# Rates, masks, stores and gathers of the residual at other places in a two-layer kernel

## What was changed

The rates are computed before the sequence lengths are waited for, with the second copy of picked weights in the middle of their polynomial, and their inputs are issued earlier on ScalarE's queue. The masks of groups 4 to 15 are made by GpSimd, and those of groups 2 and 3 later on VectorE; GpSimd's gathers of session weights are spread between its other work, and the hi part of B moves behind the GELUs. The residual stores move from SyncE's queue to ScalarE's, each right after the block's last hi part. On GpSimd's queue the first residual gather goes ahead of the first row gather and the second one behind the third row gather. In the last stage one split goes ahead of an addition.

```diff
@@ -410,15 +411,6 @@
                 sp.dma_start(u[:, g % 2].rearrange("p k h b -> p k (h b)"),
                              x_steps[g].rearrange("(k p) h b -> p k (h b)", p=P)).then_inc(s_xt[g], 16)
 
-            def store_result(g):
-
-                for i in range(KC):
-                    wait_result(sp, g, i)
-                for a in range(NA):
-                    tok = slice(CPA * BPT * g, CPA * BPT * (g + 1))
-                    sp.dma_start(x1_rows[a, :, tok].rearrange("(k p) n -> p k n", p=P),
-                                 u[:, g % 2, :, CPA * a:CPA * (a + 1), :].rearrange("p k h b -> p k (h b)")).then_inc(s_res[g], 16)
-
             load_steps(0)
             for i in range(2 * GPT, 3 * GPT):
                 sp.dma_start(x_sb[:, i, :], xg[i]).then_inc(s_x[i], 16)
@@ -427,9 +419,7 @@
                 sp.dma_start(x_sb[:, i, :], xg[i]).then_inc(s_x[i], 16)
             sp.dma_start(up_sb[:, :, :], up.rearrange("h d m -> (h d) m").rearrange("(j p) m -> p j m", p=P)).then_inc(s_l1, 16)
             sp.dma_start(down_sb[:, :, :], down.rearrange("h m d -> m h d")).then_inc(s_l1, 16)
-            store_result(0)
             load_steps(2)
-            store_result(1)
             load_steps(3)
             sp.wait_ge(s_z0, 2)
             sp.dma_start(k_rev[:, :, T:KLEN], zeros[:, :, :]).then_inc(s_kr, 16)
@@ -457,8 +447,6 @@
             sp.wait_ge(s_hd, 2 * NG)
             load_toeplitz(2)
             load_toeplitz(3)
-            store_result(2)
-            store_result(3)
             store_rows(0)
             store_rows(1)
             store_rows(2)
@@ -551,15 +539,32 @@
                 b = slice(BPT * g, BPT * (g + 1))
                 nc.gpsimd.tensor_tensor(u_lo[:, i, :, b], u[:, g % 2, i], u_hi[:, i, :, b], ALU.subtract).then_inc(s_ul, 1)
 
-            for i in range(2 * NA, NG):
+            def later_mask(n):
+                pool.wait_ge(s_ct, n - 3)
+                nc.gpsimd.tensor_scalar(tmask[:, n % 4, :], t_row[:, :], seq_col[:, n:n + 1], None, ALU.is_lt).then_inc(s_tm, 1)
+
+            for i in range(4, 8):
+                session_weights(i)
+            kernel_phases()
+            kernel_poles()
+            for n in range(4, 6):
+                later_mask(n)
+            for i in range(8, 10):
+                session_weights(i)
+            for n in range(6, 8):
+                later_mask(n)
+            for i in range(10, 12):
+                session_weights(i)
+            kernel_gain()
+            for i in range(12, NG):
                 session_weights(i)
             nc.gpsimd.memset(zeros[:, :, :], 0.0).then_inc(s_z0, 1)
-            kernel_phases()
-            kernel_poles()
-            kernel_gain()
             for g in range(NT):
                 for i in range(KC - (g == NT - 1)):
                     result_lo(g, i)
+                    if g < 2 and i == 2:
+                        for n in range(4 * g + 8, 4 * g + 12):
+                            later_mask(n)
 
             pool.wait_ge(s_yrow, 1)
 
@@ -588,11 +593,11 @@
                         out=out_rows, out_offset=bass.IndirectOffsetOnAxis(ap=orow_sb[:, a, j:j + 1], axis=0),
                         in_=ot(a, j), in_offset=None).then_inc(s_out, 16)
 
+            gather_x1(0)
             gather(0)
-            gather_x1(0)
             gather(1)
+            gather(2)
             gather_x1(1)
-            gather(2)
             gather(3)
             for a in range(NA):
                 put_rows(a)
@@ -603,11 +608,11 @@
             act.dma_start(w_tab[:, :, :], w_sess.rearrange("(k e) c h -> (e c) k h", k=2)).then_inc(s_tab, 16)
             act.dma_start(sid_e[:, :], sess_row.broadcast_to([NS, B])).then_inc(s_bs, 16)
             act.dma_start(bs_sb[:, :], b_sess).then_inc(s_bs, 16)
+            act.dma_start(kz[:, 0:NST], bass.AP(tensor=log_a_re.tensor, offset=0, ap=[[0, 2], [NST, C], [1, NST]])).then_inc(s_kin, 16)
+            act.dma_start(kz[:, NST:NST + 1], bass.AP(tensor=log_dt.tensor, offset=0, ap=[[0, 2], [1, C], [1, 1]])).then_inc(s_kin, 16)
             act.dma_start(b2_col[:, :], bass.AP(tensor=b2.tensor, offset=0, ap=[[0, BPG], [1, C], [1, 1]])).then_inc(s_b2, 16)
             for i in range(2):
                 act.dma_start(w2_sb[HID * i:HID * (i + 1), :], w2).then_inc(s_w2, 16)
-            act.dma_start(kz[:, 0:NST], bass.AP(tensor=log_a_re.tensor, offset=0, ap=[[0, 2], [NST, C], [1, NST]])).then_inc(s_kin, 16)
-            act.dma_start(kz[:, NST:NST + 1], bass.AP(tensor=log_dt.tensor, offset=0, ap=[[0, 2], [1, C], [1, 1]])).then_inc(s_kin, 16)
 
             def gelu(m, r):
 
@@ -641,6 +646,13 @@
 
                 wait_result(act, g, i)
                 nc.scalar.copy(u_hi[:, i, :, BPT * g:BPT * (g + 1)], u[:, g % 2, i]).then_inc(s_uf, 1)
+
+            def store_result(g):
+
+                for a in range(NA):
+                    tok = slice(CPA * BPT * g, CPA * BPT * (g + 1))
+                    act.dma_start(x1_rows[a, :, tok].rearrange("(k p) n -> p k n", p=P),
+                                  u[:, g % 2, :, CPA * a:CPA * (a + 1), :].rearrange("p k h b -> p k (h b)")).then_inc(s_res[g], 16)
 
             def kernel_hi():
 
@@ -669,11 +681,11 @@
                 cond_hi(n)
             act.wait_ge(s_wb, 32)
             nc.scalar.copy(wb_hi[:, :, :], wb_t).then_inc(s_wh, 1)
-            nc.scalar.copy(b_hi[:, :], b_t).then_inc(s_wh, 1)
             for r in range(4):
                 gelu(2, r)
             for n in range(2, 4):
                 cond_hi(n)
+            nc.scalar.copy(b_hi[:, :], b_t).then_inc(s_wh, 1)
             kernel_turns()
             for g in range(NT - 1):
                 m = 2 * g + 2
@@ -700,10 +712,12 @@
                     for r in range(4):
                         gelu(m + 2, r)
                 result_hi(g, KC - 1)
+                store_result(g)
             spread(NT - 1)
             turned_hi(NT - 1)
             for i in range(KC):
                 result_hi(NT - 1, i)
+            store_result(NT - 1)
             act.wait_ge(s_l1, 48)
             act.wait_ge(s_tu, NG)
             nc.scalar.copy(up_hi, up_sb[:, :, :]).then_inc(s_uph, 1)
@@ -764,11 +778,8 @@
                 V.tensor_copy(w_raw[:, 2 * i:2 * i + 2, :], bank[5 + i][:, 2 * HID * i:2 * HID * (i + 1)].rearrange("p (n h) -> p n h", h=HID)
                               ).then_inc((s_wa, s_wm)[i], (1, 2)[i])
 
-            picked_weights(0)
-            dve.wait_ge(s_bm, 1)
-            V.tensor_copy(bias_h[:, :], bank[4][:, 0:B // 2]).then_inc(s_bh, 1)
-
-            def exp_small(dst_p, dst_scale, z, tmp_k, tmp_r):
+
+            def exp_range(dst_p, dst_scale, z, tmp_k, tmp_r):
 
                 link(V.tensor_scalar(tmp_k, z, LOG2E, ROUND, ALU.mult, ALU.add))
                 link(V.tensor_scalar(tmp_k, tmp_k, ROUND, -126.0, ALU.subtract, ALU.max))
@@ -776,14 +787,20 @@
                 link(V.scalar_tensor_tensor(tmp_r, tmp_k, -LN2_LO, tmp_r, ALU.mult, ALU.add))
                 V.tensor_scalar(dst_scale, tmp_k, 127.0, 2.0 ** 23, ALU.add, ALU.mult)
                 link(V.tensor_scalar(dst_p, tmp_r, EXP_COEFFS[0], None, ALU.mult))
-                for c in EXP_COEFFS[1:]:
+
+            def exp_steps(dst_p, tmp_r, coeffs):
+
+                for c in coeffs:
                     link(V.scalar_tensor_tensor(dst_p, dst_p, c, tmp_r, ALU.add, ALU.mult))
 
             N1 = NST + 1
 
             def kernel_rates():
                 dve.wait_ge(s_kin, 48)
-                exp_small(ks[:, 2, 0:N1], ksc[:, 0:N1], kz[:, :], ks[:, 0, 0:N1], ks[:, 1, 0:N1])
+                exp_range(ks[:, 2, 0:N1], ksc[:, 0:N1], kz[:, :], ks[:, 0, 0:N1], ks[:, 1, 0:N1])
+                exp_steps(ks[:, 2, 0:N1], ks[:, 1, 0:N1], EXP_COEFFS[1:4])
+                picked_weights(1)
+                exp_steps(ks[:, 2, 0:N1], ks[:, 1, 0:N1], EXP_COEFFS[4:])
                 link(V.scalar_tensor_tensor(ke[:, :], ks[:, 2, 0:N1], 1.0, ksc[:, 0:N1].bitcast(F32), ALU.add, ALU.mult))
                 dt = ke[:, NST:N1]
                 for i, v in enumerate((1.0, float(NJ))):
@@ -818,6 +835,8 @@
                 dve.wait_ge(s_hu, n + 1)
                 if n >= 2:
                     dve.wait_ge(s_tu, n - 1)
+                if n >= 4:
+                    dve.wait_ge(s_tm, n - 3)
                 V.scalar_tensor_tensor(c_t[:, n % 2, :], cond_banks(n // 2)[n % 2][:, :], b2_col[:, 0:1], tmask[:, n % 4, :],
                                        ALU.add, ALU.mult).then_inc(s_ct, 1)
 
@@ -953,16 +972,16 @@
                     last = V.tensor_scalar(orow_sb[:, a, :], perm_sb[:, :], float(T * a), None, ALU.add)
                 last.then_inc(s_yrow, 1)
 
+            picked_weights(0)
+            dve.wait_ge(s_bm, 1)
+            V.tensor_copy(bias_h[:, :], bank[4][:, 0:B // 2]).then_inc(s_bh, 1)
+            kernel_rates()
             dve.wait_ge(s_seq, 16)
             link(V.tensor_tensor(seq_part[:, :, :], seq_sb[:, :].rearrange("p (n b) -> p n b", b=BPG),
```

(13 more changed lines are left out.)

## The program it belongs to

```python
def cond0(x):                                  # x [64, 32, 512]
    h = gelu(einsum('bct,bch->bht', x * cmask, W_sess[session]) + b_sess[session])
    return (einsum('bht,hs->bst', h, W2) + b2) * (t < seq_len)
def ffn0(c):                                   # c [64 * 32, 512]
    w = softmax of the two largest of c @ W_router.T, else 0
    return c @ W_base.T + b_base + 2 * einsum('ter,te,eor->to', c @ A.T, w, B)
def cond1(u):                                  # causal convolution over 512 steps
    dtA = (-exp(log_A_real) + 1j * A_imag) * exp(log_dt)
    K = 2 * real(sum_n Cs * exp(dtA * l)),  Cs = C * (exp(dtA) - 1) / A
    return (conv(u * mask, K) + u * mask * D) * mask
def ffn1(y):                                   # 16 heads of 32 features, M = 128
    return unpermute(gelu(y[:, perm] @ up) @ down)
x = x + ffn0(cond0(x));  x = x + ffn1(cond1(x))
```

## Where the time went without the edit

| what | us |
|---|---|
| time, median of 3 runs | 191.19 (188.83 to 192.32) |
| the profiled execution's own time | 189.43 |
| its span in the trace | 187.5 |
| TensorE busy | 162.5 (87%) |
| VectorE busy | 127.8 (68%) |
| ScalarE busy | 81.4 (43%) |
| GpSimd busy | 74.0 (39%) |
| TensorE busy from 38.0 to 116.0 us | 76.7 of 78.0 |
| TensorE busy from 8.0 to 38.0 us | 22.0 of 30.0 |
| mean granted TensorE clock from 12.0 to 16.6 us | 0.63 of full speed |
| ScalarE busy from 160.0 to 180.0 us | 16.5 of 20.0 |

### Its profile

The page is one execution under the profiler, slowest core; times in us unless marked ns, Lnnn a source line. Parts: engine busy times, 40 slices in busy tenths (PEclk is TensorE's granted clock), DMA queues, the critical chain, the costliest instruction groups (busy, mean ns, idle before and its releaser), DMA issues.

```text
span 187.5 us, 4189 instructions
## 1 busy us (share of the span) xinstructions
PE 162.5 (87%) x1649; PEld 85.8 (46%) x1660; DVE 127.8 (68%) x329; ACT 81.4 (43%) x118; POOL 74.0 (39%) x106
## 2 busy tenths in 40 slices
PE   7946869699999999999999999899889989799720
PEld 2512544146545455446348445899756442112100
DVE  5579979839978799997465733544573687888510
ACT  0437945656062642522453014100056448899900
POOL 3477882746120043200063007002777762286430
PEclk9978999999999999999999999999999999999995
DMA  3999998000066000651189999995899999078760
GB/s 97 258 328 323 376 372 194 2 0 0 3 224 225 5 0 0 224 200 34 14 245 343 349 348 350 367 383 201 276 310 344 400 410 374 21 183 349 302 280 8
DMA packets 32179, 40.90 MB, mean 218 GB/s; under 512 B 6592, under 2 KB 24160, under 8 KB 32160
## 3 DMA queue, kind: packets, MB, share of 16 engines
q1 hardware_dynamic: 27464, 27.55, 45.4%
q0 software_dynamic: 3968, 12.98, 18.7%
q10 hardware_dynamic: 728, 0.10, 0.3%
HBM read 27.96 MB, written 12.66 MB: 217 GB/s over the span
## 4 chain that ended last, share of the span: by engine, by line
PE 42%; DMA 19%; DVE 18%; ACT 9%; issue 6%; SPq 2%; ACTq 1%; POOL 1%; DVEq 0%; POOLq 0%
PE duo L1186 16%; DMA y_rows<-wb 6%; PE duo L1195 5%; DMA ph<-y_rows,yrow_sb 4%; PE duo L1365 4%; ACT hid L715 4%; DMA seq_sb<-in_seq_len 3%; DMA y_rows<-c_hi 3%; PE duo L1344 3%; DVE tmask L814 3%; ACT hid L617 3%; DMA toep<-y_rows,yrow_sb 2%; PE duo L1148 2%; PE duo L1163 2%; PE duo L1139 2%
## 5 line engine op out<-in xcount | busy, mean ns | idle before, releaser
L715 ACT ACTIVATE hid<-duo 128x1024 f32<-128x1024 f32 x32 | 31.0, 1021 | 29.1 <-PE duo L1365 28.2
L1186 PE MATMUL duo<-c_hi,wb 128*128 128x512 f16 x128 | 41.6, 379 | 0.6
L552 POOL TENSOR_TENSOR u_lo<-u,u_hi 128x512 bf16<-128x512 f32 x15 | 17.2, 1163 | 59.1 <-ACT u_hi L643 59.1
L617 ACT ACTIVATE hid<-duo,bias_h 128x512 f32<-128x512 f32 x32 | 19.6, 691 | 19.8 <-PE duo L1127 19.8
L1186 PE MATMUL duo<-c_lo,wb 128*128 128x512 bf16 x53 | 20.1, 379 | 0.0
L1186 PEld LDWEIGHTS duo<-c_hi,wb 128*128 128x128 f16 (+1 forms) x128 | 12.5, 98 | 16.5 <-issue 3.4
L940 DVE SCALAR_TENSOR_TENSOR u<-duo,bb_col,u 128x512 f32<-128x512 f32 x16 | 11.4, 745 | 9.8 <-PE duo L1195 9.7
L1376 PE MATMUL duo<-hid,down_sb 128*32 128x512 f32 x128 | 17.0, 605 | 1.0 <-ACT hid L715 1.0
L1365 PE MATMUL duo<-tmask,c_t 32*128 32x512 f16 (+1 forms) x192 | 13.2, 377 | 4.5 <-DVE tmask L1080 2.6
L643 ACT CAST u_hi<-u 128x512 f16<-128x512 f32 x16 | 9.7, 624 | 14.5 <-DVE u L940 14.4
L484 POOL DMA_INDIRECT w_raw<-in_w_sess,row_w x12 | 11.6, 968 | 7.8 <-DVE row_w L753 4.4
(11 more groups left out here) (208 smaller groups left out, 306.0 us busy)
## 6 DMA issues: line engine op xcount, KB each, us to landing
x_sb<-in_x SPq DMA_DIRECT2D x16, 256.0 KB, 6.1
u<-in_x_steps SPq DMA_DIRECT2D x4, 1024.0 KB, 5.3
x_rows<-u SPq DMA_DIRECT2D x8, 512.0 KB, 5.3
x_sb<-k_rev SPq DMA_DIRECT2D x16, 256.0 KB, 5.7
toep<-k_rev SPq DMA_DIRECT2D x8, 256.0 KB, 5.0
y_rows<-c_hi SPq DMA_DIRECT2D x4, 512.0 KB, 8.3
toep<-in_w_base_t SPq DMA_DIRECT2D x1, 1024.0 KB, 8.1
ph<-k_rev SPq DMA_DIRECT2D x4, 256.0 KB, 6.0
```

The source lines that it names most:

```text
L552: nc.gpsimd.tensor_tensor(u_lo[:, i, :, b], u[:, g % 2, i], u_hi[:, i, :, b], ALU.subtract).then_inc(s_ul, 1)
L617: nc.scalar.activation(hid0[:, (4 * m + r) % 8, :], cond_banks(m)[r][:, :], ACT.Gelu, bias=bias_h[:, 4 * m + r:4 * m + r + 1]).then_inc(s_ ...
L715: nc.scalar.activation(hid1[:, 2 * v % 8:2 * v % 8 + 2, :], ps_u(v)[:, :, :], ACT.Gelu).then_inc(s_ug, 1)
L1186: mm(acc[:, :], w[:, k, P * i:P * (i + 1)], c[:, g % 2, k, :], start=(k == 0 and w is wb_hi and c is c0_hi), stop=False, skip_group_check= ...
```

## On the chip

The edit cost 2.6% of the run time.

| | before | changed |
|---|---|---|
| median, us | 190.59 (188.83 to 192.32, 4 runs) | 194.68 (194.47 to 195.43, 4 runs) |
| profiled execution's own time, us | 189.43 | 195.43 |
| its span, us | 187.5 | 193.6 |
| TensorE busy, us | 162.5 | 163.6 |
| VectorE busy, us | 127.8 | 128.5 |

The ratio is 1.0265 (95% interval 1.0216 to 1.0314): the change made the kernel slower. The forecast was 187.9 us and faster.

The account below looks back on a forecast made before the run. It took TensorE to bound the kernel from 38 to 116 us, with only the start and the tail able to move the end: 191.2 - 2.0 (start) - 1.3 (later waits) = 187.9 us, range 185.3 to 190.6.

Parts of the forecast that it names:

- 3.3 us were forecast: Whole kernel: 2.0 us saved at the start plus 1.3 us at TensorE's two later waits in the tail.
- the issues of the first residual gather: Tail, GpSimd's queue: four added issues, 5.1 us, ahead of the first row gather, were to fit in 13.9 us idle.
- TensorE's first wait: Tail: first of three waits for split heads, 2.6 us together; forecast unchanged, give or take 1 us.
- its strongest way to the other side: Tail: last residual store lands near 128 us, row gather starts at 133, TensorE waits 2.8 us more; 193.0 us.
- next to nothing: From 38 to 116 us, TensorE-bound: later masks on GpSimd and stores from another queue, given no saving.
- The start: Up to the first routing step: 0.7 us from earlier rates plus 1.3 us from masks leaving VectorE, together 2.0 us.
- 0.4 us of delay: Start, VectorE: second copy of picked weights some 0.4 us later, first masked tile about 1 us earlier.
- 1.3 us for four masks: Ahead of the first routing step at 28.23: four masks from 26.09 on leave VectorE, saving 1.3 us.
- The later waits: Tail: TensorE's second and third waits for split heads removed by the later second residual gather and earlier split, 1.3 us.

## Afterwards

### Why the prediction was wrong

**The main cause.** The kernel is slower because the first gather of residual rows now stands ahead of the first gather of convolution rows on GpSimd's queue. This exchange alone, made in the kernel before, took it from 189.67 to 196.87 us (ratio 1.037, 1.029 to 1.045). Undone alone in the changed kernel, it brought 188.23 us (ratio to before 0.995, 0.990 to 1.000) where the full change measured 194.68 (ratio 1.0265, 1.0216 to 1.0314). With the pair put back, all the rest of the change is worth 1.4 us by the medians, which the interval does not set clearly apart from nothing, where 3.3 us were forecast.

**How it costs 6.1 us.** That is the distance of the two profiled executions (spans of 193.6 and 187.5 us); the medians are 4.1 us apart, since the profiled execution was 1.2 us faster than the median before (189.43 against 190.59) and 0.8 us slower than it after (195.43 against 194.68). The sum runs along the traces. The first residual gather may only start when the last residual store has landed, at 127.50 us, since it reads what that store writes. Its four issues end at 133.06, so the first row gather goes out at 133.36 instead of 130.25: 3.1 us. Its transfer then takes 7.71 us instead of 4.68, with the megabyte of the residual gathers issued ahead of it and the next row store beside it, while the DMA engines were busy throughout (a share of 1.04 from 136 to 142 us): 3.0 us. How much of this is the gathers' and how much the store's no run separates. The first up products start 6.13 us late (142.39 against 136.26). TensorE has nothing else in its program order, so it stood for 7.07 us (1.16 before), and the granted clock was 0.50 from 142 to 145 us; 12 up products took 1.47 us instead of 0.83, and from the first to the fifth unit's up products it took 16.31 us instead of 15.34: 1.0 us. From the fifth to the ninth unit 1.0 us came back (8.27 instead of 9.30 us); the later second residual gather and the earlier split both bear on this stretch, and no run separates them. 6.13 + 0.97 - 1.03 = 6.07, and the last output row was sent 6.08 us later (186.25 against 180.17).

**The step that failed: the issues of the first residual gather, 5.1 us ahead of the first row gather, "can be issued while GpSimd now idles 13.9 us", and TensorE's first wait was put down as unchanged, give or take 1 us.** The idle time was read as free time. It was not free for this work: the gather depends on a store that lands at 127.5 us, 2 us before the row store that GpSimd was waiting for (129.5). Of 13.9 us idle only those last 2 us could be used, against 5.1 us of issues. The time of issue of a gather is not enough; one has to ask when its input is there. The forecast named this case as its strongest way to the other side, with the store near 128 us and the row gather at 133 us, which is just what the trace shows. But it took this for the less likely case, and priced it at 2.8 us more waiting and 193.0 us, still within 2%: the transfer behind the residual's (3.0 us) and the stretch at half clock (1.0 us) were left out of it. TensorE's wait grew by 5.9 us.

**The store's queue: given no price, and none shows.** The forecast took the move of the stores to another queue as worth next to nothing. With the stores back on SyncE's queue the kernel took 195.58 us, and the last store landed at 127.81 instead of 127.50 us. Both have the residual gather first; with the row gather first the queues were not compared, nor what the eight issues cost ScalarE itself (0.37 to 1.47 us each). The Trainium skill, in "DMA: Bandwidth & Descriptors", section "Issuing engines are not separate DMA queues", says that DMAs started by different engines "run on the same 16 DMA engines and interleave"; the two landing times, 0.3 us apart, agree.

**The start: 2.0 us were forecast, 1.0 to 1.7 us came, and nearly all of it was given back.** The rates in the idle time worked as said: they began at 9.09 instead of 12.61 us, and the second copy of weights was not delayed at all, where 0.4 us of delay was expected. But in this profile the first masked tile came only 0.6 us earlier, since it now waited 1.28 us for its products: the first two products' stages ran in the same place as before. Of the 1.3 us for four masks taken from VectorE, the two masks made later took part back, one of them 1.01 us long beside GpSimd instead of about 0.35. By the turn of the first block's routed rows 0.96 us was won (36.50 against 37.46).

Another profile of the same start came out better. With only the pair of gathers put back, the program is the same up to there, but the rates' input landed sooner: the rates began at 8.43 us, the second copy came at 10.66 us, and TensorE waited 1.08 us for it instead of 2.38. Its granted clock stayed at 1.00 from 12 to 14 us (0.55 in the kernel before, 0.60 in the changed one), the first masked tile came at 13.85 us and the turn at 35.78 us, 1.7 us sooner than before the change. The run with masks 4 to 15 back on VectorE too shows this better start as well (rates from 8.41 us), the run with the stores back on SyncE's queue the other one (from 9.39 us, turn at 36.44). So what the start brought went with the landing of that input.

Then the gain was lost. At the same turn of the second block it stood at 62.71 against 61.84 us, and the convolution's u_lo products at 118.40 against 118.17 (118.00 with the pair put back). From one turn to the other TensorE took 26.21 us instead of 24.38. VectorE's part there, its timeline in the kernel after and GpSimd's beside it:

```profile
44.07 3.87 DVE L827 TENSOR_SCALAR w_raw<-w_raw,cmask 128x64 f32<-128x64 f32 x2
...
49.32 1.56 DVE L827 TENSOR_SCALAR w_raw<-w_raw,cmask 128x64 f32<-128x64 f32 x2
```

```profile
44.33 3.38 POOL L540 TENSOR_TENSOR u_lo<-u,u_hi 128x512 bf16<-128x512 f32 x3
47.69 6.24 POOL L544 TENSOR_SCALAR tmask<-t_row,seq_col 128x512 f16<-128x512 f16 x4
53.91 1.16 POOL L540 TENSOR_TENSOR u_lo<-u,u_hi 128x512 bf16<-128x512 f32 x1
```

The first of the two maskings of weights at 44.07, about 0.25 us where nothing is beside it, lasted 3.70 us, until GpSimd's three subtractions had ended at 47.7. The Trainium skill, in "GPSIMD Engine Reference", section "Specifications", says that GpSimd shares its SBUF interfaces with VectorE, with contention for instructions in a two-port mode or with two SBUF inputs; that this VectorE instruction lasted until GpSimd's subtractions ended agrees, though no run took the ports themselves apart. Putting masks 4 to 15 back on VectorE, beside the right order of gathers, started the convolution's u_lo products at 117.20 instead of 118.00 us (118.12 and 118.40 in two more profiles with the masks on GpSimd). So the masks on GpSimd cost 0.8 to 1.2 us of TensorE's time up to there, by one profile without them. In the time it was 187.92 against 188.23 us, less than the intervals resolve.

The masks are not the larger part of what was given back. Without them on GpSimd the way from the first turn to the second still took 25.78 us, 1.4 us more than in the kernel before, and of 2.3 us won at the first turn (35.12 against 37.46) 1.0 us was left at the u_lo products. The hold stayed, at 3.68 us. There the three subtractions stand in a row behind the last four session gathers, which the change put after the poles' gain; in the kernel before those gathers had been issued by 22 us, the first subtraction ran by itself, and VectorE was held twice, in a mask of 1.30 us and a masking of 1.03 us, together about 1.7 us longer than they take alone, where the one hold here adds 3.4. That the place of these gathers costs the 1.4 us is argued from these durations and not shown: no run moves them alone. So "next to nothing" for the later masks was wrong by about 1 us: TensorE is busy 98% from 38 to 116 us, but the chain that ended last leaves it for VectorE there (3.78 us in maskings alone at 44.15), so that work taken off or held up on VectorE can still move the end.

**The later waits: 1.3 us were forecast.** The two later waits (0.69 and 0.80 us, at the sixth and the ninth unit) are gone in the changed kernel; 0.4 us of waiting came in at two other units, and 1.0 us was won by the ninth. With the pair of gathers put back, however, TensorE waits 0.93 us at the thirteenth unit, whose split on VectorE waited just as long for rows of the fourth gather: in that run it was issued at 160.10 us, right behind the second residual gather. From the ninth unit's up products to the last send that run needs 20.04 us, the kernel before 19.27. The mechanism was right for the waits looked at; the fourth row gather, now behind the second residual gather, was not followed to the one who waits for it. That the residual's bytes made these rows late (they landed 6.5 us after the first issue) is argued, not tested.

### What to carry to other kernels

Idle time of a queue's engine is only worth something to work whose inputs have landed by then: before a gather is moved forward, look up when the store that it reads lands, and count both its issues and its bytes against everything behind it. A transfer needed 20 us later should not stand ahead of the one that TensorE waits for, and count for a wait of TensorE also what its clock then costs: here waits of 6.3 to 7.8 us were each followed by a stretch at half clock. Taking small work off VectorE to GpSimd was no gain here, where the two then ran side by side; look at the durations of VectorE's instructions in the stretch, not only at their number.

### What the runs showed that I had not expected

- A mask of 128x512 16-bit elements takes 0.35 us on VectorE and 1.57 us on GpSimd (median of 12), and a masking of 128x64 elements on VectorE, 0.25 us by itself, lasted 3.7 to 4.1 us beside three GpSimd subtractions in a row, in all the profiles of the changed kernel and its variants.
- After 7.07 us without work TensorE's clock was granted at 0.50 for the next 3 us. The two other kernels with the residual first show the same after waits of 6.26 and 7.81 us: 12 up products in 1.47 us in each, 0.83 us in the others. From the first to the fifth unit the three took 16.31, 16.69 and 16.18 us instead of 15.34, so 0.8 to 1.4 us came on top of the wait.
- The first row gather's time to landing grew from 4.68 us to 7.31, 7.71 and 7.87 us in those three kernels, with four residual gathers issued ahead of it. In the one with 7.31 us nothing else of the program was changed.
- The changed start ran in two ways in its four profiles. Where the rates' input landed 0.7 us sooner, TensorE's gap before its second products was 1.1 instead of 2.4 us, the granted clock stayed at 1.00, and the first masked tile came some 2 us sooner.
